# Counting numbers of two broadcast comparisons read from PSUM instead of SBUF, in a graph network's first pass over its edges

### What does this kernel compute?

```
# layer 0: for each edge, the row of its source under its relation, summed by destination
seg = dst * R + etypes
per_node_rel = segment_sum(feat[src], seg).reshape(N, R, D_in)
out = einsum('nri,rio->no', per_node_rel, weight)
# layers 1 (three times) and 3: a normalised sum over neighbours
x = segment_sum(norm[:, None] * h[src], dst)
# layer 2: an MLP of each edge, summed by destination, then a GRU cell
```

### What was edited?

The counting numbers of the two broadcast comparisons (0 to 127, and the 98 key numbers) are copied once from SBUF into PSUM bank 3, after the last use of the banks by the set-up work. Both comparisons take them from there. The one value that bank 3 held moves to the bank's last column. Everything else, the per-tile one-hot comparison among it, still reads the numbers in SBUF.

```diff
+        iota_up = sem("iota_up")
+        lo_iota, key_iota = m.ps[:, 3, 0:P], m.ps[:, 3, P:P + PKEYS]
...
-            nc.tensor.matmul(m.ps[0:1, 3, 0:1], m.wides[:], m.ones_col[:], start=True, stop=True).then_inc(summed_wide, 1)
+            nc.tensor.matmul(m.ps[0:1, 3, BANK - 1:BANK], m.wides[:], m.ones_col[:], start=True, stop=True).then_inc(summed_wide, 1)
...
-                dve.tensor_tensor(m.los[:, v % 2, :, :], m.iota[:, :].unsqueeze(1).broadcast_to([P, SLOTS, P]),
+                dve.tensor_tensor(m.los[:, v % 2, :, :], lo_iota.unsqueeze(1).broadcast_to([P, SLOTS, P]),
                                   m.pair_lo[:, bass.ds(w * SLOTS, SLOTS)].unsqueeze(2).broadcast_to([P, SLOTS, P]),
                                   ALU.is_equal)
-                dve.tensor_tensor(m.keys[:, v % 2, :, :], m.key_iota[:, :].unsqueeze(1).broadcast_to([P, SLOTS, PKEYS]),
+                dve.tensor_tensor(m.keys[:, v % 2, :, :], key_iota.unsqueeze(1).broadcast_to([P, SLOTS, PKEYS]),
                                   m.pair_key[:, bass.ds(w * SLOTS, SLOTS)].unsqueeze(2).broadcast_to([P, SLOTS, PKEYS]),
                                   ALU.is_equal).then_inc(keyed, 1)
...
-            dve.tensor_scalar(m.fast[:], m.ps[0:1, 3, 0:1], 0.5, None, ALU.is_lt)
+            dve.tensor_scalar(m.fast[:], m.ps[0:1, 3, BANK - 1:BANK], 0.5, None, ALU.is_lt)
+            dve.wait_ge(bank_placed, len(banks))
+            dve.tensor_copy(lo_iota, m.iota[:]).then_inc(iota_up, 1)
+            dve.tensor_copy(key_iota, m.key_iota[:]).then_inc(iota_up, 1)
+            dve.wait_ge(iota_up, 2)
```

### What does the profiler show before the change?

The page is one execution under the profiler, slowest core; times in us unless marked ns, Lnnn a source line. Parts: engine busy times, 40 slices in busy tenths (PEclk is TensorE's granted clock), DMA queues, the critical chain, the costliest instruction groups (busy, mean ns, idle before and its releaser), DMA issues. The chain is left out here.

```text
span 6220.4 us, 123526 instructions
## 1 busy us (share of the span) xinstructions
PE 4372.7 (70%) x29268; PEld 3394.4 (55%) x29268; DVE 3288.7 (53%) x10030; ACT 1436.1 (23%) x4471; POOL 3523.7 (57%) x3284
## 2 busy tenths in 40 slices
PE   7975555555555555555978876888888888888677
PEld 3333333333333333335978875776767777667577
DVE  3356666666666666663021125665666665666522
ACT  1111111111111111111000003444444444444310
POOL 0348777777878777780000005777777777777200
PEclk9975555555555555556989878999999999999888
DMA  3422122221222112223957843333333333333157
GB/s 143 177 79 63 22 63 63 63 63 22 63 63 63 33 52 63 63 63 126 402 230 285 342 165 110 105 105 104 105 105 104 105 104 104 105 104 105 37 239 279
DMA packets 460015, 729.81 MB, mean 117 GB/s; under 512 B 125388, under 2 KB 346860, under 8 KB 453516
## 3 DMA queue, kind: packets, MB, share of 16 engines
q1 hardware_dynamic: 354748, 566.47, 24.7%
q0 software_dynamic: 105168, 162.05, 11.6%
HBM read 590.03 MB, written 138.14 MB: 117 GB/s over the span
## 5 line engine op out<-in xcount | busy, mean ns | idle before, releaser
L922 POOL DMA_INDIRECT store<-p_table,store x1612 | 1535.9, 953 | 1465.3 <-ACT store L881 977.0
L607 POOL DMA_INDIRECT store<-rel_table,store x1612 | 1938.7, 1203 | 572.9 <-issue 490.9
L631 PE MATMUL ps<-store 128*65 128x128 f32 x3224 | 1051.3, 433 | 997.5 <-DMA store<-rel_table,store 581.5
L631 PEld LDWEIGHTS ps<-store 128*65 128x65 f32 x3224 | 487.0, 211 | 1401.5 <-DVE store L669 707.9
L953 PE MATMUL ps<-arena,ident 128*128 128x128 f32 x3224 | 783.5, 327 | 374.3 <-DVE arena L993 345.8
L677 DVE TENSOR_TENSOR arena<-arena,ps 65x128 f32 x1612 | 454.2, 282 | 818.6 <-PE ps L631 692.7
L759 PE MATMUL ps<-arena 128*128 128x192 bf16 x9604 | 801.5, 247 | 71.8 <-DMA arena<-counts 71.7
L953 PEld LDWEIGHTS ps<-arena,ident 128*128 128x128 f32 x3224 | 524.7, 204 | 599.8 <-DVE arena L993 549.2
L759 PEld LDWEIGHTS ps<-arena 128*128 128x128 f16 x9604 | 799.4, 98 | 73.8 <-DMA arena<-counts 72.8
L1002 DVE TENSOR_TENSOR arena<-arena,ps 128x128 f32 x1612 | 464.9, 288 | 650.3 <-PE ps L963 339.9
L569 ACT CAST arena<-ps 128x392 f32 (+1 forms) x784 | 388.1, 495 | 1674.5 <-PE ps L622 1665.6
(11 more groups left out here) (126 smaller groups left out, 3573.3 us busy)
## 6 DMA issues: line engine op xcount, KB each, us to landing
arena<-counts SPq DMA_DIRECT2D x336, 896.0 KB, 6.6
arena<-q_table SPq DMA_DIRECT2D x1612, 64.0 KB
counts<-arena SPq DMA_DIRECT2D x84, 896.0 KB
rel_table<-arena SPq DMA_DIRECT2D x49, 1024.0 KB, 3.8
store<-rel_table,store POOLq DMA_INDIRECT x1612, 2.6
store<-p_table,store POOLq DMA_INDIRECT x1612, 2.6
arena<-counts SPq DMA_DIRECT2D x28, 224.0 KB, 3.1
p_table<-arena SPq DMA_DIRECT2D x1, 3136.0 KB, 10.8
```

The source lines that it names most:

```text
L607: pool.indirect_dma_start(feat[:, u, 0:D], None, table, bass.IndirectOffsetOnAxis(ap=stage[:, u:u + 1], axis=0)).then_inc(landed[u], 16)
L631: nc.tensor.matmul(m.ps[0:D + 1, u % 3, 0:P], feat[:, u, :], onehot[:, u % THIRD, :], start=True, stop=True).then_inc(summed, 1)
L922: pool.indirect_dma_start(m.feat[:, u, :], None, table, bass.IndirectOffsetOnAxis(ap=m.stage[:, u:u + 1], axis=0)).then_inc(landed[u], 16)
```

### How long did it take before?

| what | us |
|---|---|
| median of three runs | 6219.62 |
| lowest, highest run | 6215.25, 6224.84 |
| the profiled execution's own time | 6222.35 |
| span in that execution's profile | 6220.4 |
| GpSimd busy | 3523.7 (57%) |
| TensorE matmul busy | 4372.7 (70%) |
| VectorE busy | 3288.7 (53%) |
| ScalarE busy | 1436.1 (23%) |

### Faster or slower?

The kernel now needs 6.1% less time.

| | before | after |
|---|---|---|
| median of four runs, us | 6221.69 | 5841.78 |
| lowest to highest, us | 6215.25 to 6224.84 | 5839.13 to 5846.85 |
| span of the profiled execution, us | 6220.4 | 5845.0 |
| gathers of the first pass, busy us and mean ns | 1938.7, 1203 | 1555.1, 965 |

The ratio of after to before is 0.9392, 95% interval 0.9375 to 0.9408: the kernel is 6.1% faster, by 380 us. Four of the eight added lines stand ahead of the pass, so line 607 of before is 611 of after, 631 is 635, 661 is 665, 664 is 668, 669 is 673 and 677 is 681.

What follows compares the result with a forecast made beforehand. The prediction took GpSimd issuing row gathers to bound the first pass. From 6220 us it took off 416 for held gathers and added 6, giving 5810 us, range 5780 to 5885.

Steps and rivals of the forecast that it cites:

- mechanism: In the first pass, GpSimd's gathers are kept off SBUF while VectorE reads two SBUF tensors; one PSUM operand ends the wait.
- Who bounds: First pass: GpSimd issuing 1612 row gathers sets the pace, 1203 ns busy and 305 ns of issue gap each.
- The held time, 416 us: First-pass gathers stop waiting for the two long comparisons: 1203 down to about 945 ns, times 1612, 416 us saved.
- VectorE keeps up: First pass at 1.25 us per gather: VectorE, busy 0.94 us per gather, would be 75% busy, TensorE 63%.
- The allowance for collisions: First pass: collisions of a nearly filled VectorE with gathers landing may cost 0 to 80 us.
- PSUM reads are not slower for these comparisons: The two long comparisons, 681 and 556 ns, should stay within some 20 ns when reading PSUM.
- The way to the slow side: Long repeated-operand PSUM reads at half rate: VectorE about 1 us more per window, kernel near 6380 us; slower given 0.03.

### Why was the prediction right, and where one term was off?

The kernel got 380 us faster, to 5841.78 us; the prediction said 5810 us with a range of 5780 to 5885. Its mechanism was right and one term was too large.

**The main cause**: in the first pass GpSimd issues 1612 gathers back to back and sets the pace, and a gather that began under one of VectorE's two long comparisons, or up to some 0.16 us ahead of it, was held until it was over. That happened as long as a comparison had both inputs in SBUF; one input in PSUM ends it. The gathers' mean fell from 1203 to 965 ns, 383.6 us over the pass, and the pass became 383.6 us shorter. With the operands swapped (the counting numbers back in SBUF, the other, constant operand in PSUM) the gathers took 959 ns and the kernel 5843.24 us: two inputs in SBUF is the condition, not which one. The Trainium skill, page "SBUF — State Buffer", section "SBUF: two separate sides", says that VectorE and GpSimd share one pair of SBUF ports as an exclusive lock, taken by a VectorE instruction in a two-port mode, or, against GpSimd work that reads SBUF, by one with two SBUF inputs. The trace agrees on the condition (a gather of 1.74 us beside two SBUF inputs, 0.95 beside one). The section also says that whichever of the two starts first holds the pair for its whole instruction. That is not what these gathers show, and the measurement decides: one that began 0.16 us ahead of a comparison was held all the same, and a comparison that began 0.62 us into a gather of 0.94 took its usual 0.68.

**Who bounds**: said to be GpSimd, by its busy time plus 305 ns gaps. Right: the gaps were 490.9 us before and 491.0 after, and the 383.6 us taken off the gathers came off the pass in full.

**The held time, 416 us**: the prediction took the mean down to 945 ns. This is the mis-sized term: it measured 965 ns, 383.6 us. It rested on the belief that only the two long comparisons hold gathers. The per-tile comparison of 128 columns, one SBUF tensor and one scalar per partition, holds them too: two gathers that began within 0.07 us of such a comparison's start took 1.03 and 1.04 us in place of 0.94, and the longest gather left took 1103 ns. With its numbers moved to PSUM as well the mean was 944 ns and the gathers took 1521.0 us, 417.7 less than before, against the 416 forecast; the kernel took 5812.12 us, a ratio to before of 0.9357 against 0.9392. In the trace of before this shows only faintly, since holds of 0.1 us stand beside holds of 0.7.

**VectorE keeps up**: the prediction said 75% busy at the new pace; it measured 75.6% from 1500 to 1600 us, and TensorE 61.6% where 63% was said. The allowance for collisions, 6 us within 0 to 80, wasn't needed: the gathers of the pass waited for another engine only once, 82.0 us for ScalarE, in both kernels.

**PSUM reads are not slower for these comparisons**: said to change by no more than 20 ns. The low comparison took 681 ns before and after, the key comparison 556 and 552 (both from 800 to 2200 us). One of the rows it was argued from was misread: the 912 ns of the reduction from PSUM are a mean over three shapes, and 768 columns alone took 958.

**The way to the slow side** was PSUM read at half rate, with 3.3 us of VectorE per window of 8 nodes (784 of them) and a kernel near 6380 us. It did not occur. Its sum did not hold either: VectorE's 0.94 us per gather make about 1.9 us per window, and 1 us more gives 2.9, still below the 3.1 us that a window took before, so by the prediction's own rows even this kernel would have been faster.

### What carries over to other kernels?

When GpSimd issues gathers back to back, look at the spread of their durations, not the mean: a median of 962 under a mean of 1203 ns meant that something held some of them. Lay the timeline of the held ones beside VectorE's, and if a two-input operation on SBUF runs there, put one input in PSUM. Such a cost does not show in VectorE's own times, and it isn't proportional to columns: moving only the longer comparison's numbers to PSUM brought 5.2%, only the shorter's 2.9%, and both 6.1%. The move is not always free: the one-input comparison of 128 columns took 342 ns from PSUM against a median of 278 from SBUF. Here that still paid, as VectorE was not what set the pace.

### What did the runs show of the hardware?

- A held gather does not end right after the comparison that holds it. The one of 1.74 us ended 0.83 us after the key comparison. With one comparison alone left on two SBUF inputs, three held gathers of 1.66, 1.66 and 1.15 us each ended 0.82 us after it, nearly the 0.94 us of a gather left alone. So what such a comparison holds up stands near the gather's start: comparisons that began 0.49 us and 0.62 us after a gather's start did not hold it, those that began 0.16 us after it did.
- Between these comparisons and the gathers the hold is one-sided: the low comparison's mean was 681 ns with the gathers held and 681 ns with them free.
- With the per-tile comparison of 128 columns (one SBUF tensor and a scalar) the hold goes both ways. It holds gathers by about 0.1 us, and a per-tile comparison that began 0.57 us into a gather took 0.42 us, in the kernel with only the key comparison moved. In the kernel after the comparison took 247 to 506 ns, with a median of 278:

```profile
L673 DVE TENSOR_SCALAR store<-iota,local x1612: 247/278/506, 387.2 to 2421.1; 128x128 f32<-128x128 f32 x180
```

With its tensor in PSUM that comparison took 342 ns on the mean and 345 at most, and the longest gather took 992. So left alone it takes about 278 ns from SBUF and 342 from PSUM. The Trainium skill, page "VectorE: DVE Perf Modes", section "Mode 2×_2P — use both read ports for one tensor", describes a mode for such operations that reads one SBUF tensor through both ports and can't be used from PSUM. The higher price from PSUM and the absence of any hold there fit that, though no run here shows the mode itself.
